# Rate row of layer 3 on one partition, and the second bitlinear weight's absolute sums behind layer 1's tanh and sign pass

## What was changed

The rates of layer 3's decay arrive as one row on one partition with a row of minus the ages beside it. They are capped on POOL, exponentiated on ACT, and an outer product on PE (one row of contraction) gives rate times minus age for every token and channel; the two arguments of the late exponential are no longer added but each exponentiated and the results multiplied. The loads of ages move into the load of x. On ACT both absolute sums of weight 1 move behind layer 1's tanh, copy, square and sign pass; on PE its total moves behind layer 1's output matmuls, and on DVE its mean and reciprocal move behind the update of x. Two warming matmuls near the start are taken out.

```diff
@@ -66,6 +66,7 @@
 LOWEST = -3.0e38
 QMAX = 127.0
 LIMIT = 30.0
+W_LIMIT = 60.0
 FLOOR = 1e-8
 LN_FLOOR = float(np.log(FLOOR))
 LN_HALF = float(np.log(0.5))
@@ -90,7 +91,7 @@
     return range(b * PER_BANK, min(ROUTED, (b + 1) * PER_BANK))
 
 
-def build(nc, heads_in, k_own_in, k_rest_in, x_in, late_in, w_up, w_dn, w_dn_short, pick, l1_w, l2_w1, l2_w2, vec_in, rows_in,
+def build(nc, heads_in, k_own_in, k_rest_in, x_in, rates_in, late_in, w_up, w_dn, w_dn_short, pick, l1_w, l2_w1, l2_w2, vec_in, rows_in,
           w_gate, w_lin, out):
     with ExitStack() as ctx:
         def sb(name, shape, dt=F32):
@@ -106,9 +107,10 @@
         gamma = heads[:, WU + COND + EXPERTS:]
         k_own = sb("k_own", [P, CH, TOK])
         k_rest = sb("k_rest", [P, CH, REST])
-        x_ch = sb("x_ch", [P, CH * (TOK + EXPERTS)])
+        x_ch = sb("x_ch", [P, CH * (TOK + EXPERTS) + 2])
         xT = x_ch[:, 0:CH * TOK]
-        router = x_ch[:, CH * TOK:].rearrange("p (c e) -> p c e", c=CH)
+        age, not_first = (x_ch[:, CH * (TOK + EXPERTS) + i:CH * (TOK + EXPERTS) + i + 1] for i in range(2))
+        router = x_ch[:, CH * TOK:CH * (TOK + EXPERTS)].rearrange("p (c e) -> p c e", c=CH)
 
         wide = sb("wide", [P, 2 * CH - 1, P])
         idf = wide[:, CH - 1]
@@ -129,10 +131,9 @@
         lin_raw = sb("lin_raw", [P, HC, C])
 
 
-        late = sb("late", [P, 2 * C + 3])
-        late_k, late_rate = late[:, 0:C], late[:, C:2 * C]
-        minus_age, age, not_first = (late[:, 2 * C + i:2 * C + i + 1] for i in range(3))
-        late_arg = sb("late_arg", [P, C])
+        late_k = sb("late_k", [P, C])
+        rates = sb("rates", [1, C + P])
+        late_pow = sb("late_pow", [P, C])
         late_cap = sb("late_cap", [P, C])
         late_row = sb("late_row", [P, 2, C])
         late_dec = sb("late_dec", [P, 3])
@@ -209,6 +210,7 @@
 
         dec = ps[:, 6, 0:LAYERS * CH]
         total_ps = [ps[:, b, at:at + 1] for b, at in ((5, 500), (5, 501), (5, 502))]
+        late_ps = ps[:, 7, C:2 * C]
         carry_ps = ps[:, 5, 504:504 + 2 * CH]
         down_ps = ps[:, 7, 0:C]
 
@@ -237,8 +239,9 @@
         ident_done, zeros_done, turns_done, gamma_done, dn_zeroed = (
             sem(n) for n in ("ident_done", "zeros_done", "turns_done", "gamma_done", "dn_zeroed"))
         ld_w1b = sem("ld_w1b")
-        ld_late, late_rates, late_args, late_den, late_num, late_decs, carried = (
-            sem(n) for n in ("ld_late", "late_rates", "late_args", "late_den", "late_num", "late_decs", "carried"))
+        ld_late, ld_rates, rates_cap, rates_exp, late_powers, late_capped, late_exp, late_den, late_num, late_decs, carried = (
+            sem(n) for n in ("ld_late", "ld_rates", "rates_cap", "rates_exp", "late_powers", "late_capped", "late_exp",
+                             "late_den", "late_num", "late_decs", "carried"))
         ld_w = [sem(f"ld_w{i}") for i in range(3)]
         ld_gate = [sem(f"ld_gate{i}") for i in range(2)]
         dve_step, act_step, pool_step = sem("dve_step"), sem("act_step"), sem("pool_step")
@@ -298,7 +301,7 @@
                 sp.dma_start(up_w[:, at], w_up[:, at]).then_inc(ld_up[b], 16)
                 if b == 1:
                     sp.dma_start(pick_bits[:], pick).then_inc(ld_const, 16)
-                    sp.dma_start(late[:], late_in).then_inc(ld_late, 16)
+                    sp.dma_start(late_k[:], late_in).then_inc(ld_late, 16)
             sp.wait_ge(dn_zeroed, 1)
             sp.dma_start(dn_w[0:SHORT, UPT - 1], w_dn_short).then_inc(ld_dn[0], 16)
             for b in range(UP_BANKS):
@@ -392,6 +395,8 @@
             nc.gpsimd.memset(y_tok[1][:, C:C + 1], (C * L1_NORM_EPS) ** 0.5)
             nc.gpsimd.memset(y_tok[2][:, C:C + 1], (C * L2_EPS) ** 0.5)
             nc.gpsimd.memset(hid[:, HID:HID + 1], (HID * L2_EPS) ** 0.5).then_inc(memset_done, 1)
+            pool.wait_ge(ld_rates, 16)
+            nc.gpsimd.tensor_scalar(rates[:, 0:C], rates[:, 0:C], W_LIMIT, LOWEST, ALU.min, ALU.max).then_inc(rates_cap, 1)
             row_kv(0, k_own[:])
             cap_rest()
             cap_bonus(0)
@@ -406,13 +411,14 @@
 
             pool.wait_ge(decays, 1)
             link(nc.gpsimd.tensor_scalar(late_dec[:, 0:1], tf[:, 3:4], 0.5, 0.5, ALU.mult, ALU.add))
-            pool.wait_ge(ld_late, 16)
+            pool.wait_ge(ld_x, 16)
             link(nc.gpsimd.tensor_tensor(late_dec[:, 1:2], late_dec[:, 0:1], age, ALU.pow))
             nc.gpsimd.tensor_tensor(late_dec[:, 2:3], late_dec[:, 1:2], not_first, ALU.mult).then_inc(late_decs, 1)
-            nc.gpsimd.tensor_scalar(late_cap[:], late_k, LIMIT, LOWEST, ALU.min, ALU.max)
-            pool.wait_ge(late_rates, 1)
-            link(nc.gpsimd.tensor_scalar(late_arg[:], late_arg[:], minus_age, 0.0, ALU.mult, ALU.add))
-            nc.gpsimd.tensor_tensor(late_arg[:], late_arg[:], late_cap[:], ALU.add).then_inc(late_args, 1)
+            pool.wait_ge(ld_late, 16)
+            nc.gpsimd.tensor_scalar(late_cap[:], late_k[:], LIMIT, LOWEST, ALU.min, ALU.max).then_inc(late_capped, 1)
+            pool.wait_ge(late_powers, 1)
+            pool.wait_ge(late_exp, 1)
+            nc.gpsimd.tensor_tensor(late_row[:, 0], late_pow[:], late_cap[:], ALU.mult).then_inc(late_den, 1)
 
             pool.wait_ge(comb_split, 1)
             cap_bonus(2)
@@ -424,7 +430,7 @@
             add_bonus(1, 1, 5 * CH + 1)
             add_back(1, 1, 3, num1_sum)
             pool.wait_ge(late_den, 1)
-            nc.gpsimd.tensor_tensor(late_row[:, 1], late_row[:, 0], late_k, ALU.mult).then_inc(late_num, 1)
+            nc.gpsimd.tensor_tensor(late_row[:, 1], late_row[:, 0], late_k[:], ALU.mult).then_inc(late_num, 1)
             ternary(0)
             pool.wait_ge(sumsq, 1)
 
@@ -515,6 +521,7 @@
             nc.scalar.dma_start(heads[:], heads_in).then_inc(ld_heads, 16)
             tables_of(LN_EXP)
             nc.scalar.dma_start(x_ch[:], x_in).then_inc(ld_x, 16)
+            nc.scalar.dma_start(rates[:], rates_in).then_inc(ld_rates, 16)
             act_e.wait_ge(ld_heads, 16)
             nc.scalar.activation(dec0[:, 0], wu[:, 0], ACT.Exp).then_inc(act_step, 1)
             act_e.wait_ge(cond_sum, 1)
@@ -526,6 +533,8 @@
             act_e.wait_ge(k_min, 1)
             nc.scalar.activation(row[:, :, 0, 0:TOK], k_min_own[:], ACT.Exp).then_inc(ek_ready, 1)
             bonus_of(0)
+            act_e.wait_ge(rates_cap, 1)
+            nc.scalar.activation(rates[:, 0:C], rates[:, 0:C], ACT.Exp).then_inc(rates_exp, 1)
             act_e.wait_ge(k_min_r, 1)
             nc.scalar.activation(row[:, :, 0, TOK:], k_min_rest[:], ACT.Exp).then_inc(ek_ready, 1)
             act_e.wait_ge(ld_x, 16)
@@ -552,8 +561,9 @@
             act_e.wait_ge(best, 1)
             nc.scalar.activation(top[:, 3:4], top8[:, 0, 0:1], ACT.Exp, scale=-1.0,
                                  bias=top8[:, 0, 1:2]).then_inc(share, 1)
-            act_e.wait_ge(ld_late, 16)
-            nc.scalar.activation(late_arg[:], late_rate, ACT.Exp).then_inc(late_rates, 1)
+            nc.scalar.activation(late_pow[:], late_ps, ACT.Exp).then_inc(late_powers, 1)
+            act_e.wait_ge(late_capped, 1)
+            nc.scalar.activation(late_cap[:], late_cap[:], ACT.Exp).then_inc(late_exp, 1)
             tables_of(SILU)
             act_e.wait_ge(up_done, 1)
             nc.scalar.activation(h[:, 0:SHARED].rearrange("p k t -> p (k t)"), ps[:, 0, 0:SHARED * TOK],
@@ -568,16 +578,13 @@
             tables_of(LN_EXP)
             act_e.wait_ge(den_sum, 2)
             recip(mix[:, 1:3, :, 0], mix[:, 1:3, :, 0])
-            act_e.wait_ge(late_args, 1)
-            nc.scalar.activation(late_row[:, 0], late_arg[:], ACT.Exp).then_inc(late_den, 1)
             tables_of(GELU)
-            weights_abs(1)
-
             act_e.wait_ge(down_done, 1)
             nc.scalar.activation(t_tok[:], down_ps, ACT.Tanh, scale=0.5).then_inc(tanh_ready, 1)
             nc.scalar.activation(x[:], down_ps, ACT.Copy).then_inc(x_ready, 1)
             square_y(1)
             ternary_out(0, 1)
+            weights_abs(1)
             weights_abs(2)
             act_e.wait_ge(x_ready, 2)
             nc.scalar.activation(t_tok[:], x[:], ACT.Tanh, scale=0.5).then_inc(tanh_ready, 1)
@@ -827,16 +834,16 @@
             rounded(0, y_r[:], y_gam[:], y_quant)
             gate(2)
             copy_turned(1)
-            mean = sent(weight_mean(1))
-            nc.vector.tensor_copy(carry[:], carry_ps).then_inc(carried, 1)
-            after(mean)
-            weight_inverse(1)
             dequant(0)
             dve.wait_ge(out_done, 1)
             dve.wait_ge(dq_ready, 1)
             dve.wait_ge(x_ready, 1)
             nc.vector.scalar_tensor_tensor(x[:], out_ps[1], s_(0, DQ), x[:], ALU.mult, ALU.add).then_inc(x_ready, 1)
 
+            mean = sent(weight_mean(1))
+            nc.vector.tensor_copy(carry[:], carry_ps).then_inc(carried, 1)
+            after(mean)
+            weight_inverse(1)
             scan_forward(3, 1)
             apply_gate(2)
```

(16 more changed lines are left out.)

## The computation

```python
# scan part, in every layer (k = v = side input, r = x)
tf    = sigmoid(sum(time_emb))
decay = exp(-exp(w)) * (0.5 + 0.5 * tf)
ek    = exp(min(k, 30)); ekv = ek * v
# a, b: running sums forward and backward: a = a*decay + ekv ; b = b*decay + ek
num = nf + nb - ekv + exp(min(u + k, 30)) * v
den = df + db - ek + exp(min(u + k, 30))
y   = sigmoid(r) * num / max(den, 1e-8) * (0.8 + 0.2 * tf)
# layer 0: y -> routed Silu experts (top 2 of 8) and a shared one
# layer 1: bitlinear(y): activations in 8 bits, weights in {-1, 0, 1}
# layer 2: bitlinear(layer_norm(gelu(silu(bitlinear(y, w1)))), w2)
def weight_quant(w):
    scale = 1.0 / clip(mean(abs(w)), 1e-5)
    return clip(round(w * scale), -1, 1) / scale
# layer 3: gelu(y @ g0) * (y @ g1) @ w_linear, in fp8
```

## The kernel as it stood

| | |
|---|---|
| median of 3 runs | 56.41 us (56.24 to 56.66) |
| the profiled execution's own time | 56.32 us |
| its span | 54.5 us (cores 53.9 to 54.5) |
| PE busy | 46.7 us (86%) |
| DVE busy | 44.6 us (82%) |
| ACT busy | 38.9 us (71%) |
| POOL busy | 27.0 us (50%) |
| DMA | 11.42 MB, mean 210 GB/s |
| chain that ended last | DVE 30%, PE 9%, issue 3%, ACT 2% |

### One profiled run, no edit

How to read it: one execution, slowest core, us unless ns; L and a number is a source line. 1 busy time by engine, 2 the same in 40 slices (tenths; PEclk the granted TensorE clock), 3 DMA queues, 4 the chain that set the end, 5 groups by cost and what they waited for, 6 DMA issues and landing times. The chain is left out here.

```text
span 54.5 us, 1019 instructions; the slowest of 8 cores (53.9 to 54.5 us)
## 1 busy us (share of the span) xinstructions
PE 46.7 (86%) x322; PEld 40.4 (74%) x322; DVE 44.6 (82%) x127; ACT 38.9 (71%) x75; POOL 27.0 (50%) x56
## 2 busy tenths in 40 slices
PE   2999799999999999999974678999997578999900
PEld 2998689999889889899944232999995357777700
DVE  3027899778999999997889999999999969999430
ACT  1719477958907899998708999889998798658000
POOL 4703894456889975914879560043029990000000
PEclk9999999999999999999996555555599999999999
DMA  0598989999999899999999999996300000000002
GB/s 0 144 245 190 281 243 283 293 263 350 345 319 252 220 289 397 418 366 348 307 328 283 355 355 301 361 337 265 150 0 0 0 0 0 0 0 0 0 0 96
DMA packets 3273, 11.42 MB, mean 210 GB/s; under 512 B 508, under 2 KB 1196, under 8 KB 2628
## 3 DMA queue, kind: packets, MB, share of 16 engines
q1 hardware_dynamic: 2980, 11.18, 65.4%
q10 hardware_dynamic: 288, 0.19, 1.3%
HBM read 11.23 MB, written 0.13 MB: 208 GB/s over the span
## 5 line engine op out<-in xcount | busy, mean ns | idle before, releaser
L958 PE MATMUL ps<-ones 128*128 128x128 f32 x64 | 11.2, 336 | 2.1 <-ACT t_tok L583 1.1
L958 PEld LDWEIGHTS ps<-ones 128*128 128x128 f32 x64 | 10.1, 240 | 2.6 <-ACT t_tok L583 1.3
L372 POOL TENSOR_SCALAR raw<-raw,w_inv 128x1024 f32<-128x1024 f32 (+1 forms) x5 | 5.2, 1044 | 7.7 <-DVE w_inv L680 4.4
L652 DVE TENSOR_TENSOR_SCAN back<-row,ps 128x255 f32<-128x255 f32 x12 | 7.5, 663 | 0.2 <-ACT row L530 0.2
L1003 PE MATMUL ps<-y,up_w 128*128 128x128 f32 x52 | 6.8, 282 | 0.0
L1003 PEld LDWEIGHTS ps<-y,up_w 128*128 128x128 f32 x52 | 6.1, 192 | 0.2
L1022 PE MATMUL ps<-dn_w,h 128*128 128x256 f32 x26 | 6.0, 382 | 0.0
L648 DVE TENSOR_TENSOR_SCAN mix<-ps,row 128x128 f32<-128x128 f32 x16 | 5.9, 405 | 0.0
L1022 PEld LDWEIGHTS ps<-dn_w,h 128*128 128x128 f32 x26 | 4.8, 190 | 0.6
L486 ACT ACTIVATE w_abs_out<-raw 128x1024 bf16<-128x1024 f32 (+2 forms) x4 | 4.6, 1154 | 0.0
L994 PE MATMUL ps<-mix,wide 128*128 128x128 f32 x12 | 3.5, 384 | 0.0
(11 more groups left out here) (187 smaller groups left out, 117.8 us busy)
## 6 DMA issues: line engine op xcount, KB each, us to landing
gate_raw<-in_w_gate SPq DMA_DIRECT2D x2, 1024.0 KB, 22.9
raw<-in_l_w SPq DMA_DIRECT2D x2, 512.0 KB, 13.8
raw<-in_l_w SPq DMA_DIRECT2D x1, 1024.0 KB, 15.9
rows<-in_rows_in SPq DMA_DIRECT2D x1, 1024.0 KB, 19.4
lin_raw<-in_w_lin SPq DMA_DIRECT2D x1, 1024.0 KB, 25.3
up_w<-in_w_up SPq DMA_DIRECT2D x1, 688.0 KB, 8.3
dn_w<-in_w_dn SPq DMA_DIRECT2D x1, 640.0 KB, 9.8
up_w<-in_w_up SPq DMA_DIRECT2D x1, 512.0 KB, 9.4
```

The lines of the kernel that those rows point to most:

```text
L372: nc.gpsimd.tensor_scalar(raw[i][:, part], raw[i][:, part], w_inv[:, i:i + 1], ROUND, ALU.mult, ALU.add).then_inc(w_round, 1)
L652: return nc.vector.tensor_tensor_scan(back[:, BACK_OF[l], c, k, 0:T - 1][:, ::-1], row[:, c, k, 1:T][:, ::-1], decay(l, c, T - 1), 0.0, AL ...
L958: nc.tensor.matmul(ps[:, bank, 0:P], ones[:], ones[:], start=True, stop=True)
```

## On the chip

Change in run time: +8.8%.

The changed kernel takes 61.65 us (median of 10 runs, 61.02 to 63.72) against 56.43 us of the kernel before in the same series (56.24 to 56.82): ratio 1.088, 95% interval 1.083 to 1.093. It is 5.2 us slower; 57.9 us had been forecast, in a range of 57.0 to 58.7. The ratio leaves out the slower runs, and the profiled run of the changed kernel, 62.06 us, is one of these, but in a run of 61.94 us that counts the cores lie about as far apart (55.5 to 60.1 us).

A forecast was written before the change was run, and what follows sets the result against it. DVE and ACT were taken to hold the end in turn around the change, with a serial chain from layer 2's first tanh on. Sum: 56.4 + 1.2 + 0.2 + 0.1 = 57.9 us, range 57.0 to 58.7.

The forecast's parts named there:

- the prediction had 0.3 us: At the front: +0.2 us at POOL's product and +0.1 us from ACT's late exponential reaching the end.
- The step that put a small load and a 0.40 us cap ahead of POOL's product: At the front: POOL's product at 4.96 us now stands behind both, estimated at +0.2 us.
- the way to the other side: Sign passes have slack; earlier x and PE relief from removed warming matmuls remain: 56.0 us; within 1% 0.10, over 1% faster 0.05.
- The step on the second weight's scale: Around weight 2: ternary passes start 1.1 us later, sign passes and weight 3's sum follow, layer 2's first tanh moves +1.2 us.
- The gain of about 0.25 us that was seen at its head: After layer 1's tanh: dequantised x comes about 0.25 us sooner, with mean, carry copy and reciprocal no longer ahead.
- The 0.1 us for the second exponential on ACT: Before the Silu table: a second late exponential, behind POOL's cap, adds 0.4 us on ACT, 0.1 counted as reaching the end.

The follow-up runs named there:

- the weight part alone: Kernel before plus only the later sums, total, mean and reciprocal of weight 1; rates and both warming matmuls as before: 58.0 us against 57.11, ratio 1.022.
- the rates part of the change alone: Changed kernel with weight 1's sums, total and mean back where they were; the two warming matmuls stay out: 60.75 us against 57.11, ratio 1.067.

## Review

### Why the prediction was wrong

The main cause of the outcome is at the front, where the prediction had 0.3 us and the slowest core lost 4.7 us: POOL's first product stands behind a load that on the slowest core could be read only 5.1 us after its issue, and PE, with two warming matmuls fewer and longer idle, runs at the lower of its two clock levels for several microseconds on five of the eight cores. With both taken away (rates from a constant, warming matmuls back) the kernel took 58.38 us, 1.027 of the kernel before; with the whole change it took 61.65, 1.088. The rest, 1.1 us of the trace, is the later scale of the second weight, which was forecast.

- The step that put a small load and a 0.40 us cap ahead of POOL's product and gave both together 0.2 us failed: the wait for the load was in effect put at nothing. The cap is 0.39 us as said, and where the load was in time the price was right: on core 4 the second forward scan came at 5.19 us instead of 5.01. But the load, 1.5 KB on one partition issued at 1.63 us, was read first at 3.96 us on the luckiest core and at 6.74 on the slowest. POOL waited 1.4 to 4.2 us, and the second forward scan came at 7.97 us instead of 5.77: 2.2 us. The size was taken as the price; what the load costs depends on when and behind what it is issued. Issued 0.44 us earlier, ahead of x, the same load held POOL for at most 1.0 us, and x then landed late instead and the kernel took 63.16 us.

- The Trainium skill, "DMA: Bandwidth & Descriptors", section "Queues, rings and completion order", says that the queues of SP and ACT run on the same 16 engines, which take turns between them packet by packet. The spread of the first reads, 3.96 to 6.74 us, is in line with that, but no row here shows the turns. That x on 128 partitions was late as well shows that one partition is not needed for it. What exactly held the load back stays open.

- The removal of the two warming matmuls stood at nothing in the sum, and in the way to the other side it was counted as "some PE relief". That had the wrong sign. The nine that stay end at 4.7 to 5.3 us; in the kernel before, eleven ran until 5.6 to 6.2, and from 7.2 us on the matmuls of layer 0 ran at the fast pace on all eight cores. With the wait for the load taken away but the warming matmuls missing, two of eight cores did not rise to the upper clock before 10.6 and 13.7 us (128 x 128 matmuls 0.43 us apart instead of 0.22), and they ended at 57.6 and 59.1 us where the others had 55.2 to 56.0. With the wait there, all eight cores rose, but five fell again without the two matmuls and two with them, in one profiled run each. The Trainium skill, "TensorE: Matmul & The Clock Gate", section "What's actually happening", has the throttled clock as the default state and activity as what releases it, and the pace of the warming matmuls agrees: on cores where none of them was fast yet, nine took 4.21 us, about 0.43 us each, and matmuls of the same size took 0.22 us each later.

- The wait costs clock too. In the changed kernel cores 0 and 6 both waited 2.5 us for the rates and had their second scan at 6.25 and 6.28 us; core 0 kept its clock and reached the router's MAX8 at 11.80 us, core 6 fell to 0.5 (1.2 GHz) from 7.4 to 10.8 us and reached it at 13.09. That is 1.3 us from the clock alone. On the slowest core it was 2.5: from the second scan, 2.2 us late, to MAX8, 4.7 us late. PE had not done the same on the two cores: core 6's clock had risen already during the warming matmuls, so that these ended at 4.71 us, not 5.25, and PE was idle twice before the fall, where core 0's was idle once. Core 6, then core 0:

```profile
5.29 0.71 PE L1044 MATMUL ps<-mix,wide 128*128 128x128 f32 x4 [0.57 <-DVE mix L655]
...
7.27 1.12 PE L1049 MATMUL ps<-bonus,wide 128*128 128x128 f32 x4 [0.63 <-POOL bonus L349]
```

```profile
5.09 0.89 PE L1044 MATMUL ps<-mix,wide 128*128 128x128 f32 x4
...
7.24 0.71 PE L1049 MATMUL ps<-bonus,wide 128*128 128x128 f32 x4 [0.62 <-POOL bonus L349]
```

- The two causes do not add, since the time is that of the slowest of eight cores and each alone is enough to slow one of them. With only the wait taken away the kernel took 60.95 us (59.34 to 61.12), 1.067 of the kernel before, with only the warming matmuls put back 61.17 us (60.83 to 62.25), 1.076, where the whole change has 1.088; with both, 58.38 us (58.24 to 58.49), 1.027.

- The step on the second weight's scale was right, in mechanism and size. It forecast that both absolute sums, the scale, the rounding on POOL, the two sign passes and the next sum on ACT all move by about 1.1 us and push the first tanh on z, layer 2's hidden layer, back by 1.2. From layer 1's tanh to that one it took 9.90 us before and 10.97 after, 1.07 us more, and the weight part alone made the kernel 1.022 times as long (1.014 to 1.030). The gain of about 0.25 us that was seen at its head is there too: the tanh on layer 2's input x follows layer 1's after 4.75 us instead of 4.98. It buys nothing, since the second weight's rounding on POOL, and with it the sign passes, now ends last.

- The 0.1 us for the second exponential on ACT, ahead of its switch to the Silu table, can't be seen: core 4, which had the load in time and kept its clock, reached layer 1's tanh at 23.31 us, against 23.52 before.

### What to carry over

A new load that an early instruction waits for is priced by what is issued around it and by the slowest core, not by its bytes: here 1.5 KB put the slowest core's second scan back by 2.2 us. Read when loads of the same queue and place land on all cores. Moving this load forward only handed the delay to the next one. Putting the waiting cap behind the product that DVE needs, or sending the rates with another load, is the obvious mend; neither was tried. Warming matmuls that seem idle work may be what bridges PE until its real work starts: look at the pace of the first real matmuls on every core before any is taken out.

### What the runs showed that was not expected

- A load's landing differs from core to core by 2.8 us within one run: the first reader of the same 1.5 KB started at 3.96 us on one core and at 6.74 on another. With the rates load put ahead of it x was issued 0.5 us later and first read at 9.4 to 10.5 us, where the kernel before had read it at 5.8 to 6.5.
- On a core whose PE clock had not risen yet, the granted clock in the profile reads 1.00 from the start; the durations (two back-to-back 128 x 128 matmuls in 1.06 us instead of 0.61) show the lower level. This was so on two cores with the wait taken away, on one with the rates part of the change alone, and on two with the rates load ahead of x. With the wait taken away, the core that ended last, at 59.1 us, has a mean clock of 0.913 in the profile, and another that ended at 55.6 us has 0.908.
- The same wait for the same load can cost one core its clock and not another (cores 0 and 6 of the changed kernel, above). Of the cores that lost it, three (2, 6 and 7) had the upper clock before 4.6 us, during the warming matmuls, and the three that kept it (0, 3 and 4) got it only at 5.5 to 6.8. What decides it stays open: the other two that lost it got it at 5.0 and 6.5.
